# Fewer stops in an interleaved projection, and a square cut into quarters, in an eight-core attention layer

### Which function is being tuned?

```python
def _L0_attn_ref(x, ln_gamma, ln_beta, w_qkv, b_qkv, w_out, b_out):
    h = (x - mu) * jax.lax.rsqrt(var + 1e-05) * ln_gamma + ln_beta
    qkv = (h @ w_qkv + b_qkv).reshape(B, T, 3, NUM_HEADS, HEAD_DIM)
    q, k, v = ...
    scores = jnp.einsum('bhqd,bhkd->bhqk', q, k) / np.sqrt(HEAD_DIM)
    attn = jax.nn.softmax(scores, axis=-1)
    out = jnp.einsum('bhqk,bhkd->bhqd', attn, v)
    ...
    return residual + out @ w_out + b_out

x = _layernorm(x + _L0_attn_ref(x, ...))
x = _layernorm(x + _L0_ffn_ref(x, ...))
```

### What does the change do?

In the projection of the next group, a tile of eight matmuls has one stop in the middle instead of three, so a step between stops has four matmuls instead of two, and a tile takes 3 steps instead of 5. In the bound, the square of 2048 columns, made in one operation ahead of four matmuls, becomes four squares of 512 columns, each ahead of its own matmul.

```diff
@@ -596,7 +596,7 @@
             sc.wait("tensor", sv, state["last_qkv_evac"])
             for kc in range(8):
-                if kc in (2, 4, 6):
+                if kc == 4:
                     yield (m, n, "mid")
                 last = kc == 7
@@ -669,14 +669,16 @@
         for (srcq, ci) in srcs:
-            sc.wait("vector", st, last_sq_read[0])
-            v_sq = sc.v(lambda e, o=sq_sb[:], a=srcq:
-                        e.tensor_tensor(o, a, a, op=AluOpType.mult))
-            sc.wait("tensor", sv, v_sq)
             sc.wait("tensor", sv, state["last_qkv_evac"])
             acc = nmax_sb[:, ci + 4:ci + 5]
             tgt = nmax_sb[:, ci:ci + 1]
             for n4 in range(4):
+                if n4 == 0:
+                    sc.wait("vector", st, last_sq_read[0])
+                v_sq = sc.v(lambda e, o=sq_sb[:, n4 * 512:n4 * 512 + 512],
+                            a=srcq[:, n4 * 512:n4 * 512 + 512]:
+                            e.tensor_tensor(o, a, a, op=AluOpType.mult))
+                sc.wait("tensor", sv, v_sq)
                 def mk(o, w, r):
@@ -686,7 +688,8 @@
                         sq_sb[:, n4 * 512:n4 * 512 + 512]))
                 t_nm = st.inc()
-                last_sq_read[0] = t_nm
+                if n4 == 3:
+                    last_sq_read[0] = t_nm
                 sc.wait("vector", st, t_nm)
```

### What does the profiler show before the change?

How to read it: one execution, slowest core, us unless ns; L and a number is a source line. 1 busy time by engine, 2 the same in 40 slices (tenths; PEclk the granted TensorE clock), 3 DMA queues, 4 the chain that set the end, 5 groups by cost and what they waited for, 6 DMA issues and landing times. The chain is left out here.

```text
span 2365.4 us, 26829 instructions; the slowest of 8 cores (2358.4 to 2365.4 us)
## 1 busy us (share of the span) xinstructions
PE 1538.7 (65%) x8552; PEld 510.7 (22%) x8552; DVE 608.2 (26%) x806; ACT 1359.8 (57%) x1478; POOL 26.1 (1%) x35
## 2 busy tenths in 40 slices
PE   1433587857867785788588848885877567364453
PEld 1211122212222221222122212221222122121111
DVE  2332312222121213211411131123122210054555
ACT  3776386547836782778187818762875488212212
POOL 0000000000000000000000000000000000000000
PEclk9766699979987898889799979997999799675565
DMA  6221000000000000000000000000000000412011
GB/s 105 80 81 45 1 1 5 1 10 1 5 10 1 1 5 10 1 5 1 10 1 6 1 9 1 5 1 9 1 5 1 1 1 1 80 36 64 7 71 71
DMA packets 44598, 44.36 MB, mean 19 GB/s; under 512 B 34993, under 2 KB 35122, under 8 KB 44466
## 3 DMA queue, kind: packets, MB, share of 16 engines
q1 hardware_dynamic: 16162, 33.72, 4.5%
q0 software_dynamic: 28304, 8.92, 3.7%
HBM read 43.16 MB, written 8.39 MB: 22 GB/s over the span
## 5 line engine op out<-in xcount | busy, mean ns | idle before, releaser
L816 ACT ACTIVATE PT_sb<-score_ps,negB_sb 128x1024 bf16<-128x1024 f32 x1024 | 1140.6, 1114 | 251.9 <-PE score_ps L751 126.9
L749 PE MATMUL score_ps<-qT_sb,kT_sb 64*128 64x512 bf16 x1024 | 406.1, 404 | 185.6 <-ACT PT_sb L816 170.8
L765 PE MATMUL pv_ps<-PT_sb,v_sb 128*64 128x512 bf16 x1024 | 410.8, 401 | 17.5 <-ACT PT_sb L816 12.7
L751 PE MATMUL score_ps<-qT_sb,kT_sb 64*128 64x512 bf16 x1024 | 413.3, 411 | 0.0
L769 PE MATMUL pv_ps<-PT_sb,v_sb 128*64 128x512 bf16 x1024 | 412.7, 403 | 0.0
L775 PE MATMUL z_ps<-PT_sb,onesb_sb 128*64 128x512 bf16 x1024 | 400.1, 391 | 0.0
L772 PE MATMUL z_ps<-PT_sb,onesb_sb 128*64 128x512 bf16 x1024 | 400.0, 391 | 0.0
L604 PE MATMUL qkv_ps<-xhq_sb,wq_sb 128*128 128x512 bf16 x1120 | 347.8, 416 | 60.3 <-DVE kT_sb L619 37.7
L749 PEld LDWEIGHTS score_ps<-qT_sb,kT_sb 64*128 64x128 bf16 x1024 | 93.4, 94 | 613.1 <-issue 612.7
L707 ACT ACTIVATE nmax_sb<-nmax_sb 128x1 f32<-128x1 f32 x8 | 1.6, 203 | 385.1 <-DVE nmax_sb L704 385.1
L826 DVE RECIPROCAL zb_sb<-z_ps 128x512 f32<-128x512 f32 x32 | 107.5, 3358 | 363.2 <-PE z_ps L775 326.7
(11 more groups left out here) (80 smaller groups left out, 869.0 us busy)
## 6 DMA issues: line engine op xcount, KB each, us to landing
xtile_sb<-x SPq DMA_DIRECT2D x32, 512.0 KB, 3.9
xres_sb<-x SPq DMA_DIRECT2D x16, 512.0 KB, 6.9
out<-u_sb SPq DMA_DIRECT2D x16, 512.0 KB, 3.8
wq_sb<-wqkv POOLq DMA_DIRECT2D x24, 256.0 KB, 4.7
wout_sb<-wout POOLq DMA_DIRECT2D x1, 2048.0 KB, 22.5
win_sb<-win POOLq DMA_DIRECT2D x1, 128.0 KB, 22.4
rw_sb<-rw POOLq DMA_DIRECT2D x1, 128.0 KB, 22.3
w2b_sb<-w2b POOLq DMA_DIRECT2D x1, 128.0 KB, 22.5
```

The costliest lines, as they stand in the source:

```text
L749: e.matmul(o, w, r, start=True, stop=True))
L751: e.matmul(o, w, r, start=True, stop=True).then_inc(st.h, 1))
L765: a=s0, b=s1: e.matmul(o, w, r, start=a, stop=b, skip_group_check=True))
L816: e.activation(out=o, in_=i_, func=AF.Exp, bias=b, scale=0.125))
```

### What were the times without the change?

| | |
|---|---|
| time, median of 3 runs | 2367.57 us (2366.59 to 2367.87) |
| profiled execution | 2366.99 us, span of its slowest core 2365.4 us |
| spans of the 8 cores | 2358.4 to 2365.4 us, mean granted clock 0.830 to 0.832 |
| ScalarE busy | 1359.8 us (57%), 1140.6 of it in 1024 exps of 1.114 us |
| TensorE busy | 1538.7 us (65%) |
| VectorE busy | 608.2 us (26%); the reciprocal at the end of each query tile 3.36 us, the product behind it 0.69 us |

### Faster or slower?

Faster: a run takes 6.0% less time than it did.

The kernel after takes 2225.93 us (median of 8 runs, 2219.89 to 2227.45) beside 2367.91 us before (8 runs); the ratio is 0.9397, 95% interval 0.9386 to 0.9408. One of the eight runs before, at 2410.23 us, was in a slower state and is left out of the ratio. The change makes the kernel 142 us faster, where 80 us were forecast.

The account below looks back on a forecast made before the run. ScalarE's exp was taken to set the attention loop's pace, 2.41 us a pair. Net gain 39 - 8 - 11 - 4 = 16 us a group, 112 over seven: 2367.6 - 112 + 2 + 30 = 2288 us, range 2245 to 2330.

Parts of the forecast that it names:

- The main cause: Between groups: 41 generator steps after the loop become one, idle ScalarE falls from about 50 to 11 us, freeing 39 a group.
- The first failed step: Bound steps in the loop: a third of ten at half clock cost about 4 us a group, 30 in all.
- The second failed step: Attention loop: fuller projection steps, bound steps and stops behind the reciprocal cost 8, 11 and 4 us a group.
- Fuller projection steps: Attention loop: two more projection matmuls cost 0.2 to 0.27 us in each of about 36 steps, 8 us a group.
- Bound steps: Attention loop: TensorE kept behind VectorE's reduction, about 1.1 us more for each of ten, 11 us a group.
- Stops just behind the reciprocal: Tile ends in the loop: more generator stops fall just behind the reciprocal, about 4 us a group.
- The square: Splitting it costs 1 to 2 us in group 0, ahead of the loop, and hides in the other groups.
- The strongest other side: Loop: clock low through all ten bound steps and several around, over 17 us a group, about 2375 us; slower 0.04.

### Why the forecast had the right direction and too small a size

**The main cause was right.** While ScalarE's exps run in a group of two heads, a generator is pulled 72 times to make the next group's projections and its bound. It had 113 steps, and the 41 that were left after the last pull ran with ScalarE idle: 52.2 us from one group's last exp to the next one's first. With two stops fewer in each of 20 tiles it has 73 steps, and only one is left after the last pull: 13.8 us, a gain of 38.4 us a group, where the forecast had 39. Both ends of that difference were taken 2 to 3 us too short (50 and 11), so that it came out nearly exact is in part luck. Two kernels show that the steps left over are the cause and not the stops themselves. The fewer stops alone took 2195.5 us. All stops kept, and the generator pulled 40 times more in a group, took 2272.2 us, also 4.2% below the kernel before, with the gap at 12.7 us.

Two terms that the forecast took off this gain were too large, the clock's and that of the loop. Either error alone would have left the time in the forecast's range of 2245 to 2330 us.

**The first failed step: the clock.** The forecast took 30 us off, because TensorE would work at half speed through a third of the bound steps that move into the loop, each of which leaves it waiting. It did so far less: in five of seven groups the granted clock was 1.00 through all of them (in one, through 38 us with TensorE busy 66% of it, 25.03 us), and in the other two it was at 0.50 for about 7 us of the loop each. That cost about 4 us there in all. The row that the forecast rested on, 0.77, was from a stretch with a change of query tile in which ScalarE stood idle for 8.4 us, another kind of stall:

```profile
591.95 4.73 ACT L816 ACTIVATE PT_sb<-score_ps,negB_sb 128x1024 bf16<-128x1024 f32 x4 [8.40 <-PE score_ps L751]
```

The fear had some ground: with two bound steps in a pair of key tiles instead of one (the kernel with 40 more pulls), the clock fell to 0.59 and 0.51, and the last query tile lost 18.9 us instead of 8.9. How much of these 10 us is the clock and how much the double wait was not separated. The Trainium skill, page TensorE: Matmul & The Clock Gate, section What's actually happening, says that the half-speed state is the default and activity releases it. The trace agrees: ahead of group 0 the clock was 0.50 over 32 us with TensorE busy 10.71 of them (core 0), and 0.97 over the 192 us of the loop behind it, TensorE busy 154.67 of them. Which of the new stretches would keep the full level could not be read from the rows before.

**The second failed step: the costs inside the loop.** The forecast had 23 us a group, and 17.2 were measured, 41 us less over seven groups:
- Fuller projection steps: 8 us forecast. A tile of three steps took 7.55 us instead of 7.23, so 0.16 us for each of the two fuller ones and not 0.2 to 0.27. In the key tiles away from the changes of query tile they cost 3.3 us. TensorE's visible wait for ScalarE, 0.18 us, was not all of its slack.
- Bound steps: 11 us forecast, 8.8 measured, 0.6 of it the low clock. TensorE held the next scores back 1.77 us from the bound's matmul, much as forecast, but a part of that fell into slack too: a pair of exps took 3.14 to 3.40 us and not 3.5. With the wait for the maximum put off to the next bound matmul, the time lost in these key tiles went from 8.9 to 0.3 us and the kernel took 2148.6 us, so the wait is nearly the whole cost of these steps.
- Stops just behind the reciprocal at the change of query tile: 4 us forecast, 5.1 measured in the changes and the first eight key tiles. That includes the fuller steps that stand there, so the split between the first item and this one is by place and not by cause.

**The square.** The forecast had 1 to 2 us for its cut, once, ahead of group 0, and nothing in the groups. The whole change took about 30 us longer than the fewer stops without the cut. By the spans of the slowest cores it is 32 us, in these parts: 2.1 us in each of the seven gaps, as the last two steps now wait for a square each behind the reciprocal (15 us); about 1 us a group in the loop (6 us, 4 of them the low clock in two groups); 5.7 us ahead of group 0, and 1 us in group 7. The remaining 4.5 us lie behind the last exp, where neither edit acts, and are not explained. The wait of ScalarE for the bound of group 0 itself was 33.6 us before, 33.8 with the fewer stops alone, 40.6 with both edits and 40.2 with the cut alone, so the cut costs 7 us there: most bound steps then wait for a square that stands behind a copy in VectorE's program, and such a step takes 3.94 us instead of 2.60. The cut alone, with the old stops, made the kernel 0.76% slower (2392.4 us), since each of 12 bound steps then has its own square in the chain, 2.39 us instead of 1.86.

**The sum.** From the forecast 80 us to the span's 139: 30 for the clock, whose 4 us are counted in the loop's 17.2, and 41 for the loop's costs, less 4 for the gap (38.4 and not 39) and less about 7 for the start, group 7 and the tail.

**The strongest other side**, the clock low through all bound steps and the time about 2375 us, did not come: the steps stood one to a pair, and the clock was low beside them for about 14 us in seven groups on the slowest core.

### What carries over to other kernels?

When a side task is pulled step by step into a loop, count its steps against the pulls: each step over the count runs alone behind the loop. Make the steps larger rather than cut them finer (the fewer stops alone took 2195.5 us, more pulls with all stops 2272.2), and put the waits of a side task ahead of its own next use of the buffer and not behind its last one, as an engine in order holds everything behind them: moving that wait took another 77 us off. A smaller piece of a side engine's work is no gain where the whole piece was already hidden: cutting the square cost about 30 us. Keep steps that leave TensorE waiting apart from each other.

### What did the runs show of the hardware?

- One bound step per pair of key tiles left the clock at 1.00 in five groups of seven (TensorE busy 66% of one such stretch) and at 0.50 for about 7 us of the loop in each of the other two. Two per pair had 0.59 and 0.51 over 24 and 30 us, although no wait of TensorE for VectorE in these stretches was longer than 1.4 us.
- A square of 2048 columns in bf16 took 1.225 us, one of 512 took 0.425 us. That is 0.52 ns a column and about 0.16 us for each operation, so four cost 1.70 us. The Trainium skill, page VectorE: DVE Perf Modes, section The TRN2 errata, puts the measured fixed part of a VectorE operation's duration at about 150 cycles, and the engine's clock at 0.96 GHz. An estimate by these two figures is 0.156 us, and these rows agree.
- Eight cores ran the same program, and their spans differed by 27 us after (2198.4 to 2225.9 us) where they differed by 7 before. A group's loop took 189.8 us on core 0 and 192.1 on the slowest, and core 0 had the higher mean clock (0.864 and 0.848). Of the 27 us some 10 lie behind the last exp. Why the clocks of the cores part was not tried.
